# Two mixture-of-experts routers of a language model tower: the three parts of the router weight as one moving operand

### What does this kernel compute?

```python
# layer 0: 8 experts, top 2
logits = xf @ Wr + br
topv, _ = lax.top_k(logits, TOPK)
weights = jax.nn.softmax(jnp.where(logits >= topv[:, 1:2], logits, -jnp.inf), axis=-1)
# h, expert_out: the 8 experts' hidden layers and outputs
out = jnp.einsum('etd,te->td', expert_out, weights)
# layer 1: 4 experts, top 2
xf = _rms(x, n2_w).reshape(-1, C)
logits = jnp.nan_to_num(xf @ gate_w.T)
probs = jax.nn.softmax(logits, axis=-1)
topv, topi = jax.lax.top_k(probs, K)
topv = topv / (topv.sum(-1, keepdims=True) + 1e-08)
```

### What does the change do?

In both routers the moving operand spans all weight parts: for the high part of the activation 3 parts (24 or 12 columns), for the low part the first 2 (16 or 8 columns). Each part has its own columns in the PSUM bank, so a token block takes 4 products. VectorE adds the three groups of columns with one tensor_reduce; in layer 0 this is an instruction ahead of the addition of the bias, in layer 1 it takes the place of a copy.

```diff
@@ phase A, VectorE
                 def logits():
                     dve.wait_ge(lg_ps.sem, lg_ps.at(t))
-                    dve.tensor_tensor(c.lg0[:, bass.ds(t * SUB, SUB), :],
-                                      bb[2][:, 0:SUB * E0].rearrange("p (s e) -> p s e", e=E0),
+                    dve.tensor_reduce(c.lg0[:, bass.ds(t * SUB, SUB), :],
+                                      bb[2][:, 0:SUB * 3 * E0].rearrange("p (s a e) -> p s e a", a=3, e=E0), AX.X,
+                                      ALU.add).then_inc(lg_sum.sem, 1)
+                    dve.wait_ge(lg_sum.sem, lg_sum.at(t))
+                    dve.tensor_tensor(c.lg0[:, bass.ds(t * SUB, SUB), :], c.lg0[:, bass.ds(t * SUB, SUB), :],
                                       c.br[:, :].unsqueeze(1).to_broadcast([P, SUB, E0]),
                                       ALU.add).then_inc(lg_kept.sem, 1)
@@ phase A, TensorE
                     for s in range(SUB):
-                        for n, (xp, p, k) in enumerate((xp, p, k) for xp, ps in ((c.xT_hi, 3), (c.xT_lo, 2))
-                                                       for p in range(ps) for k in range(KC)):
-                            m = pe.matmul(bb[2][:, s * E0:(s + 1) * E0], xp[:, bass.ds(t * TT + (k * N + s * P), P)],
-                                          c.rw3[0][:, p, k * E0:(k + 1) * E0], start=(n == 0), stop=(n == 5 * KC - 1))
+                        for xp, ps in ((c.xT_hi, 3), (c.xT_lo, 2)):
+                            for k in range(KC):
+                                m = pe.matmul(bb[2][:, s * 3 * E0:(s * 3 + ps) * E0],
+                                              xp[:, bass.ds(t * TT + (k * N + s * P), P)],
+                                              c.rw3[0][:, 0:ps, k * E0:(k + 1) * E0],
+                                              start=(s == 0 and ps == 3 and k == 0), stop=(ps == 2 and k == KC - 1),
+                                              skip_group_check=True)
@@ layer 1, VectorE
-                    dve.tensor_copy(pr[:, :, :], fb[2][:, 0:SUB * E1].rearrange("p (s e) -> p s e", s=SUB)
-                                    ).then_inc(lg_ready.sem, 1)
+                    dve.tensor_reduce(pr[:, :, :], fb[2][:, 0:SUB * 3 * E1].rearrange("p (s a e) -> p s e a", a=3, e=E1),
+                                      AX.X, ALU.add).then_inc(lg_ready.sem, 1)
@@ layer 1, TensorE
                         for s in range(SUB):
-                            for p in range(parts):
-                                for k in range(KC):
-                                    m = pe.matmul(fb[2][:, s * E1:(s + 1) * E1], xp[:, k, s * P:(s + 1) * P],
-                                                  c.rw3[1][:, p, k * E1:(k + 1) * E1],
-                                                  start=(parts == 3 and s + p + k == 0),
-                                                  stop=(parts == 2 and p == 1 and k == KC - 1), skip_group_check=True)
+                            for k in range(KC):
+                                m = pe.matmul(fb[2][:, s * 3 * E1:(s * 3 + parts) * E1], xp[:, k, s * P:(s + 1) * P],
+                                              c.rw3[1][:, 0:parts, k * E1:(k + 1) * E1],
+                                              start=(parts == 3 and s + k == 0),
+                                              stop=(parts == 2 and k == KC - 1), skip_group_check=True)
```

More of the change, by code:

```diff
@@ L187, in phase_a @@
         xm_kept, lg_ps, lg_kept = Count(c.xm_kept, 32), count("lg_ps", 1), count("lg_kept", 1)
+        lg_sum = count("lg_sum", 1)
         s_b2 = x.enter_context(nc.semaphore("ld_b2_parts"))
```

### What did one profiled run look like?

How to read it: one execution, slowest core, us unless ns; L and a number is a source line. 1 busy time by engine, 2 the same in 40 slices (tenths; PEclk the granted TensorE clock), 3 DMA queues, 4 the chain that set the end, 5 groups by cost and what they waited for, 6 DMA issues and landing times.

```text
span 2987.8 us, 54969 instructions
## 1 busy us (share of the span) xinstructions
PE 2715.6 (91%) x22016; PEld 1816.9 (61%) x22016; DVE 1903.4 (64%) x4021; ACT 1845.0 (62%) x2879; POOL 382.7 (13%) x424
## 2 busy tenths in 40 slices
PE   4899979998999999999999999999999998998888
PEld 2556646655665666566756665566657665663665
DVE  5687746677767565756576656665666666656664
ACT  3766756655666666656565666576667656665734
POOL 4666630000010001000100000000100010010000
PEclk8999989999999999999999999999999999999999
DMA  2010125433332212222222222222222122110002
GB/s 70 17 29 15 57 99 207 170 138 111 116 124 76 77 64 98 81 77 72 83 83 80 75 73 97 81 72 72 91 87 77 56 87 70 57 63 23 26 24 80
DMA packets 59612, 235.86 MB, mean 79 GB/s; under 512 B 6696, under 2 KB 25184, under 8 KB 40800
## 3 DMA queue, kind: packets, MB, share of 16 engines
q1 hardware_dynamic: 57824, 228.14, 21.9%
q0 software_dynamic: 1536, 4.20, 0.5%
HBM read 200.57 MB, written 31.72 MB: 78 GB/s over the span
## 4 chain that ended last, share of the span: by engine, by line
PE 52%; DVE 16%; ACT 11%; issue 4%; POOL 2%; DMA 0%; ACTq 0%; DVEq 0%; SPq 0%
PE up L2406 16%; PE c_down L2421 14%; PE up L2153 8%; ACT g L1668 3%; PE c_down L2478 2%; DVE c_lo L2058 2%; PE c_front L2162 2%; DVE c_mx L1922 1%; PE c_front L2175 1%; PE c_front L2288 1%; DVE c_room L1840 1%; PE c_front L2153 1%; PE c_front L2292 1%; POOL c_xlo L1476 1%; ACT L1668 1%
## 5 line engine op out<-in xcount | busy, mean ns | idle before, releaser
L2058 DVE TENSOR_TENSOR c_lo<-g,c_hi 128x512 bf16<-128x512 f32 x720 | 484.6, 690 | 313.7 <-ACT c_hi L1670 296.7
L1668 ACT ACTIVATE g<-up,b 128x512 f32<-128x512 f32 x508 | 347.9, 685 | 499.8 <-PE up L2406 484.3
L1670 ACT ACTIVATE c_hi<-g 128x512 bf16<-128x512 f32 x688 | 433.1, 630 | 25.1 <-PEq L139 3.5
L2406 PE MATMUL up<-xT,c_ring 128*128 128x512 bf16 x1536 | 370.4, 379 | 7.1 <-ACT g L1668 6.9
L2406 PE MATMUL up<-xT,ring 128*128 128x512 bf16 x1506 | 367.4, 382 | 6.7 <-DVE g L2037 6.0
L2421 PE MATMUL c_down<-ring,c_hi 128*128 128x256 bf16 x2048 | 351.9, 274 | 13.6 <-DVE c_lo L2058 6.7
L2421 PE MATMUL c_down<-c_ring,c_hi 128*128 128x256 bf16 x2048 | 349.6, 274 | 7.6 <-DVE c_lo L2058 7.5
L2421 PE MATMUL c_down<-ring,c_lo 128*128 128x256 bf16 x1024 | 280.9, 274 | 0.0
L2421 PE MATMUL c_down<-c_ring,c_lo 128*128 128x256 bf16 x1024 | 280.6, 274 | 0.0
L1476 POOL TENSOR_TENSOR c_xlo<-room,c_xhi 128x512 bf16<-128x512 f32 x48 | 55.8, 1176 | 1513.9 <-ACT c_xhi L1516 1513.9
L2421 PEld LDWEIGHTS c_down<-ring,c_hi 128*128 128x128 bf16 x2048 | 197.4, 98 | 79.2 <-issue 12.6
(11 more groups left out here) (394 smaller groups left out, 5691.3 us busy)
## 6 DMA issues: line engine op xcount, KB each, us to landing
ring<-kept_dense SPq DMA_DIRECT2D x56, 1024.0 KB, 4.8
c_ring<-kept_dense SPq DMA_DIRECT2D x56, 1024.0 KB, 4.8
c_ring<-kept_experts SPq DMA_DIRECT2D x57, 512.0 KB, 3.3
room<-in_WB SPq DMA_DIRECT2D x16, 1024.0 KB, 6.9
c_ring<-kept_experts SPq DMA_DIRECT2D x23, 384.0 KB, 3.4
kept_dense<-ring SPq DMA_DIRECT2D x8, 1024.0 KB, 4.8
kept_dense<-c_ring SPq DMA_DIRECT2D x8, 1024.0 KB, 4.8
c_ring<-in_WC SPq DMA_DIRECT2D x9, 512.0 KB, 4.5
```

Of the source, the lines that this page charges most:

```text
L1668: act.activation(g[:, h % 4, :], ub[n % 2][:, :], ACT.Gelu, bias=bias).then_inc(g_ready.sem, 1)
L1670: act.activation(hi14[:, a, :], g[:, h % 4, :], ACT.Copy).then_inc(hi_ready.sem, 1)
L2058: dve.tensor_tensor(lo14[:, a, :], g[:, h % 4, :], hi14[:, a, :], ALU.subtract).then_inc(lo_ready.sem, 1)
L2406: last = pe.matmul(ub[n % 2][:, :], r[:, wp, o + q * P:o + (q + 1) * P], xT[:, xp, q, :], start=(m == 0 and q == 0), stop=(m == 2 and q == ...
```

### How fast was the old version?

| | |
|---|---|
| median of 3 runs | 2986.19 us (2985.88 to 2988.89) |
| profiled execution, span | 2987.8 us |
| TensorE matmul (PE) busy | 2715.6 us, 91%, 22016 matmuls |
| VectorE (DVE) busy | 1903.4 us, 64% |
| ScalarE (ACT) busy | 1845.0 us, 62% |
| share of PE in the chain that ended last | 52% |

### What did the forecast say?

The prediction took TensorE to bound the kernel where the change acts. Gains of 4.3 us (layer 1) and 2.5 us (phase A), less 0.6 us for added reduces, gave 6.2 us off: 2980.0 us, range 2976 to 2986.

### Faster or slower?

About level: a run takes 0.27% more time than it did.

The changed kernel takes 2994.13 us (median of 7 runs, 2989.84 to 2995.71) against 2985.71 us of the kernel before in the same comparison (7 runs, 2983.16 to 2988.89): a ratio of 1.0027, 95% interval 1.0017 to 1.0037. It is slower by about 8 us, and the forecast was 6 us faster.

A forecast was written before the change was run, and what follows sets the result against it.

The forecast's parts named there:

- The product keeps its 26 ns when it has up to 24 columns: Both routers: remaining products stay 26 ns apart, so each phase A tile loses 24 of 40 products, 0.62 us.
- The rival that the strided operand would cost 0.11 us a product: Both routers: 256 remaining products take 0.11 us each, 28 us instead of 17, about 2997 us; slower overall given 0.05.
- TensorE bounds the kernel where the change acts, and in phase A half of its gain, 2.5 us, reaches the end: Phase A router: of 5.0 us TensorE time saved, half counts, 2.5 us, as earlier arrival at transposes only lengthens waits.
- The reduce costs 0.25 us a tile, of which a fifth counts, 0.4 us in all: Phase A, VectorE: added tensor_reduce costs 2 us in all; a fifth lies where TensorE waits for the logits, 0.4 us.
- In layer 1, 90% of the gain, 4.3 us, reaches the end: Layer 1 router: of 4.8 us TensorE time saved, 90% counts, since it stands in the chain of waits between dense products.

### Why was the prediction wrong?

It said 2980.0 us, 6 us faster; the kernel took 2994.13 us against 2985.71 us, 8 us slower (ratio 1.0027, 1.0017 to 1.0037).

The main cause is in phase A: the reduce that was added on VectorE lies on the chain that sets the length of a tile and lengthens it by 0.29 us, and with it TensorE's idle wait from 1.89 to 2.16 us, after which TensorE's clock falls to half for some 3.5 us in some tiles, 1.7 to 1.9 us each. In the seven intervals between phase A's routers the trace has 7.5 us more than before: 2.0 us of VectorE (7 x 0.29) and 5.5 us of three falls. With the reduce alone and all the old products kept, the kernel took 2994.75 us against 2985.88 us, the whole loss. With six products whose result nobody reads put into the wait of the changed kernel, the three falls were gone and it took 2987.09 us; a part of these 7.0 us, some 2 us in the trace, is clock loss near the end of phase A that the kernel before had as well. The parts do not add up: the reduce alone cost 8.9 us, layer 0's wide products alone and layer 1 alone 2.1 us each (no change lies inside the interval of both), the whole change 8.4 us.

Point by point:

- *The product keeps its 26 ns when it has up to 24 columns.* Right: four products start within 0.11 us. The rival that the strided operand would cost 0.11 us a product did not happen. TensorE was relieved by 0.6 us a tile as computed.
- *TensorE bounds the kernel where the change acts, and in phase A half of its gain, 2.5 us, reaches the end.* This is the step that failed. With only the wide products of layer 0 put in (and VectorE's old instruction), the distance between tiles without a fall stayed 45.11 us, and TensorE's wait grew to 2.06 us, with a fall of the clock behind two of four such waits. PE's 90% busy in phase A (40.49 us of a 45 us window) was misleading. In each tile VectorE waits 6.36 us for TensorE, and then TensorE waits 1.89 us for VectorE: the chain passes from one to the other, and the router's products run while it is on VectorE. The prediction had counted those waits, and drew from them only that half of the gain is lost.
- *The reduce costs 0.25 us a tile, of which a fifth counts, 0.4 us in all.* The size was near (0.29 us), its weight wrong: all of it counts, 2.0 us over the seven intervals, because the instruction stands in VectorE's fixed order directly ahead of the residual sum that the normalisation and TensorE's transposes wait for.
- *Nothing was said of the clock.* In the trace it was 5.5 of 7.5 us, the larger part of the loss. The granted clock was full from 140 to 374 us in the trace of before, with 1.9 us waits in it, and the forecast had no term for what a longer wait may do.
- *In layer 1, 90% of the gain, 4.3 us, reaches the end.* Wrong: with layer 1 changed alone the kernel took 2987.96 us against 2985.88 us, ratio 0.9998 to 1.0017, so at most 0.6 us faster. In five of eight tiles the router's first half now waits 0.80 in place of 0.40 us for GpSimd's low half of the activation, and only about 0.2 us a tile passes on. In the trace that was 0.7 us over four intervals between such routers, and the next stretch, where a clock fall had moved behind another wait, became 1.3 us longer. How often that happens over many executions was not measured.

The Trainium skill, "Perfetto Trace Analysis", section "Identifying the Most-Contended Engine", says that TensorE's matmul busy share is not a good measure of how close a kernel is to its limit, because pipelined instructions look smaller in the trace. In phase A the share misled too (PE busy of 40.5 us in 45 us, and no gain from 0.6 us less of it), but through a chain over two engines; no run here tests the page's reason.

### What carries over to other kernels?

Before work is moved from one engine to another, follow one period of the stage as a chain: at each wait, which engine ended it, and what that engine had done since its own last wait. The busy share of TensorE does not give this chain. Here 0.6 us a tile taken off TensorE, while the chain was on VectorE, left the period at 45.11 us and lengthened TensorE's wait, and an instruction added in VectorE's stretch of the chain counted in full, though it is small. A wait behind which the granted clock is still 1.00 is not safe: compare the granted clock window by window before and after, since here 0.2 to 0.3 us more of a wait was followed by falls of 1.7 to 1.9 us each.

### What was not expected of the hardware?

- TensorE's clock answered to small changes of an idle wait. At the four waits from 160 to 306 us, a wait of 1.88 to 1.89 us was followed by a full clock in all (before), 2.06 to 2.07 us by falls in two of four (layer 0's wide products alone), 2.15 to 2.16 us by falls in two and in three of four (the whole change; the reduce alone), and 0.86 us by none (the whole change with six products put into the wait). Tiles with the same wait differed, so the wait alone does not decide it.
- A product of 24 moving columns costs what one of 8 costs: about 26 ns from start to start. The Trainium skill, "VectorE: DVE Perf Modes", section "The TRN2 errata", gives a matmul max(60, 6 + columns) cycles at 2.4 GHz; an estimate from it is 25 ns for either, and the trace agrees with its 26 ns.
- More TensorE work made the kernel faster: 48 products whose result nobody reads, 0.22 us each, took 7.0 us off the changed kernel (2994.13 to 2987.09 us).
